# A two-expert mixture added up in memory by the scatter itself, gates and residual included

## The chip, the cores and the metric

The kernel runs on one core of one Trainium2 chip. The metric is the device time of one execution in microseconds. The profile is of one execution of the same program.

## The reference

There are 2 x 1024 = 2048 tokens of 512 numbers, all fp32. Three layers are applied one after the other, each to a layer norm of the running sum `x`: a mixture of experts, a state-space mixer, and the same mixture of experts again.

```python
x = x + 0.5 * ffn(layernorm(x))      # stage 1
x = x + mixer(layernorm(x))
x = x + 0.5 * ffn(layernorm(x))      # stage 2

# ffn: 8 experts, 2 per token
logits = einsum('td,ed->te', xf, gate_w)
top_w, top_i = top_k(logits, 2)
top_w = softmax(top_w)                       # two gates, together 1
y = einsum('td,edo->eto', xf, expert_w) + expert_b[:, None, :]
out = sum over the two chosen experts of gate * y[expert, token]
```

## The kernel before

**The work.** A token's result needs only two experts, so each mixture sorts its 4096 pairs (token, choice) by expert into 39 *slot tiles* of 128 slots. An expert's last tile is filled up with empty slots. An expert has 465 to 573 pairs and so 4 or 5 tiles: tiles 0 to 35 hold pairs, and 36 to 38 are empty. In stage 1 a new expert begins with tiles 4, 9, 14, 18, 23, 27 and 31, in stage 2 with 5, 10, 14, 18, 23, 27 and 31 (all counted from the inputs).

**Routing.** DVE (VectorE) chooses the two experts of each token (`choose`), and `route` works out each pair's slot, the list `table` of the token that each slot reads, the list `place` of the row that it writes, and `emap`, each tile's expert. ScalarE puts in one exponential for the gates (L587) and DVE forms the gates (L739 to L742).

**One slot tile, `n`.** GpSimd (POOL) issues an indirect DMA, the *gather* (L615), that reads 128 rows of normalised tokens from `xn_rows` in memory. TensorE (PE) transposes them (L530), ScalarE takes the high part out of PSUM (L592), DVE the low part (L753), and PE forms the product in 12 matmuls (L541). DVE adds the expert's bias and leaves the tile in `y_sb` (L762, `result`). POOL issues the second indirect DMA, the *scatter* (L609): row by row into `pair_rows`, a buffer in memory with a row of its own for every pair and for every empty slot.

`xg`, `xg_T`, the PSUM banks and `y_sb` have U = 3 places each, so `result` of tile n waits until the scatter of tile n-3 has landed. Each engine's order is written out by hand. POOL's is: gather n, then scatter n-5.

```python
def scatter(n):
    pool.wait_ge(m.y_ready, m.at(SLOT_STEPS, U + n + 1))
    nc.gpsimd.indirect_dma_start(pair_rows[:, :], ..., m.y_sb[:, n % U, :], None).then_inc(m.y_out[n % U], 16)
```

**The end of a stage.** SP waits for all scatters and reads all 8 MB of pairs back (`pick_up`, L444). `combine` (L784) then makes 32 DVE instructions of them: the residual `xres` plus gate times pair, first choice and second choice for 16 token tiles. In stage 1 DVE also takes the statistics for the next layer norm (L913), and the mixer block begins after it. In stage 2 SP stores the tiles of `xres` as they are done (L481), and the kernel ends.

**The queues around it.** In stage 1 SP stores the split expert weights to memory for stage 2 while the slot tiles run: 16 stores of 1 MB (`keep_experts`, L436). In stage 2 POOL fetches them back (`fetch_expert`, L430), experts 0, 1, 6 and 7 ahead of the slot tiles and experts 2 to 5 after the gathers 2, 4, 6 and 8. `mix_sync` and `last_sync` are SP's orders of the two stages.

## Time and profile before

| | |
|---|---|
| median of 3 runs | 1339.58 us (1339.52 to 1341.41) |
| the profiled execution, its own time | 1342.69 us |
| its span in the profile | 1340.7 us |
| PE busy | 1128.1 us, 84% |
| DVE busy | 1011.1 us, 75% |
| ScalarE busy | 544.9 us, 41% |
| POOL busy | 332.9 us, 25% |
| moved by DMA | 209.15 MB |
| granted TensorE clock, mean | 0.945 of full speed |

Stage 1's slot tiles lie at about 72 to 231 us of the span, the mixer between 272 and about 1125 us, stage 2's slot tiles at 1161 to 1306 us. "Idle before, releaser" in a row tells how long the engine stood still before an instruction and what ended that. "Issue to landing" of a DMA runs from the issuing instruction's start to the semaphore's last increment.

### The profile page before, as it was taken

The page shows a single profiled execution, that of the slowest core. Times are in us where ns is not written, and L with a number is a line of the kernel's source. Part 1 is how long each engine was busy: PE and PEld are TensorE (multiplying, and loading weights), DVE is VectorE, ACT ScalarE, POOL GpSimd, SP SyncE. Part 2 cuts the span into 40 slices and gives each one's busy share as a digit, 9 for nine tenths or more (in the row PEclk, how much of TensorE's full clock was granted, in tenths as well). Part 3 has the DMA queues.
Part 4 walks back from the last instruction along what each step waited for, and adds up shares of the span by engine and source line. Part 5 has one row for each costly group of instructions (what it writes and reads, how often), then busy time and mean ns, then how long its engine had stood idle before and what let it go on. Part 6 is the DMA issues. An engine that isn't in the chain of part 4 may idle for free.

```text
span 1340.7 us, 26540 instructions
## 1 busy us (share of the span) xinstructions
PE 1128.1 (84%) x7827; PEld 906.5 (68%) x7828; DVE 1011.1 (75%) x1620; ACT 544.9 (41%) x1248; POOL 332.9 (25%) x284
## 2 busy tenths in 40 slices
PE   5758997078768999999999999999999997499980
PEld 5636786056647787778777777777787784378860
DVE  6663333898868999998998999999989997533436
ACT  2501111036844655454645555545555455111110
POOL 1034563071001121212112112111121122256640
PEclk9999999588979999999999999999999998699995
DMA  9559654613466342433333433334324325885439
GB/s 356 212 211 409 218 163 134 227 42 110 159 204 153 84 131 80 114 88 113 104 97 94 120 92 97 104 107 110 88 93 122 85 75 193 312 318 164 164 119 374
DMA packets 111936, 209.15 MB, mean 156 GB/s; under 512 B 13710, under 2 KB 40954, under 8 KB 107542
## 3 DMA queue, kind: packets, MB, share of 16 engines
q1 hardware_dynamic: 96832, 150.86, 36.0%
q0 software_dynamic: 14784, 57.68, 12.3%
q8 instruction: 21, 0.34, 0.1%
q14 instruction: 21, 0.17, 0.0%
q10 hardware_dynamic: 278, 0.10, 0.0%
HBM read 145.67 MB, written 62.91 MB: 156 GB/s over the span
## 4 chain that ended last, share of the span: by engine, by line
PE 39%; DVE 24%; issue 9%; DMA 4%; ACT 2%; DVEq 1%; POOL 1%; SPq 0%; ACTq 0%; POOLq 0%
PE bank L1199 10%; PE bank L1105 10%; PE bank L541 7%; DVE x_c L1403 6%; PE bank L1132 3%; DVE x_c L1486 2%; DVE wts L1425 2%; DVE xres L1477 2%; PE bank L1117 2%; PE bank L1068 2%; DVE xres L784 2%; PE bank L1162 1%; PE bank L530 1%; DVE state L1467 1%; DMA pair_rows<-mix_y_sb,mix_place 1%
## 5 line engine op out<-in xcount | busy, mean ns | idle before, releaser
L1105 PE MATMUL bank<-xn_hi,w_hi 128*128 128x512 f32 x512 | 207.7, 406 | 12.8 <-DVE w_lo L1385 12.8
L1105 PE MATMUL bank<-xn_lo,w_hi 128*128 128x512 f32 x512 | 200.8, 392 | 0.0
L1105 PE MATMUL bank<-xn_hi,w_lo 128*128 128x512 f32 x512 | 200.8, 392 | 0.0
L762 DVE TENSOR_TENSOR mix_y_sb<-bank,mix_eb 128x512 f32<-128x512 f32 x78 | 54.0, 692 | 175.2 <-issue 93.4
L1199 PE MATMUL bank<-wo_hi,y_both 128*128 128x512 f32 x512 | 168.5, 400 | 2.2 <-DVE y_both L1399 1.2
L1425 DVE TENSOR_TENSOR_SCAN wts<-a_flat,ident 128x512 f32<-128x512 f32 x128 | 162.1, 1267 | 3.8 <-DMA a_flat<-a_rows 3.8
L1541 POOL TENSOR_TENSOR rs_grp<-v_grp,minus_half 128x4 f32<-128x4 f32 x32 | 69.3, 2167 | 349.2 <-DVE v_grp L1454 349.2
L592 ACT CAST mix_xg_T_hi<-bank 128x512 fp32r<-128x512 f32 x78 | 45.7, 586 | 261.7 <-PE bank L530 261.7
L1403 DVE SCALAR_TENSOR_TENSOR x_c<-x_raw,par,x_c 128x512 f32<-128x512 f32 x192 | 143.4, 761 | 10.7 <-DVE x_c L1403 0.9
L1535 POOL TENSOR_TENSOR c_ring<-c_ring,e_ring 128x512 f32<-128x512 f32 x32 | 56.8, 1775 | 321.8 <-DVE state L1467 164.1
L1105 PEld LDWEIGHTS bank<-xn_hi,w_hi 128*128 128x128 f32 x512 | 96.8, 189 | 38.1 <-DVE w_lo L1385 13.2
L615 POOL DMA_INDIRECT mix_xg<-xn_rows,mix_table x78 | 78.4, 1005 | 148.4 <-DVE mix_place L737 73.0
L1199 PEld LDWEIGHTS bank<-wo_hi,y_both 128*128 128x128 f32 x512 | 97.5, 190 | 23.4 <-DVE y_both L1399 1.6
L1105 PEld LDWEIGHTS bank<-xn_hi,w_lo 128*128 128x128 f32 x512 | 96.7, 189 | 20.8
L1327 ACT ACTIVATE x_tok<-bank,dt_tok 128x64 f32<-128x64 f32 x512 | 108.3, 365 | 5.0 <-PE bank L1117 3.4
L1105 PEld LDWEIGHTS bank<-xn_lo,w_hi 128*128 128x128 f32 x512 | 97.0, 189 | 18.4
L541 PE MATMUL bank<-mix_w_all,mix_xg_T_hi 128*128 x312 | 103.3, 413 | 3.3 <-DVE mix_y_sb L762 2.1
L1199 PE MATMUL bank<-wo_lo,y_both 128*128 128x512 f32 x256 | 100.6, 393 | 0.0
L1477 DVE SCALAR_TENSOR_TENSOR xres<-bank,rs_grp,xres 128x512 f32<-128x512 f32 x128 | 89.7, 742 | 9.7 <-POOL rs_grp L1541 9.7
L609 POOL DMA_INDIRECT pair_rows<-mix_y_sb,mix_place x78 | 77.2, 989 | 64.1 <-DVE mix_y_sb L762 55.9
L1448 DVE TENSOR_TENSOR wts<-wts,g_in 128x1024 f32<-128x1024 f32 x64 | 78.2, 1222 | 5.5 <-DVE b_dec L1437 4.6
L541 PE MATMUL bank<-mix_w_hi,mix_xg_T_hi 128*128 x156 | 65.5, 420 | 10.7 <-issue 10.7
(267 smaller groups left out, 2177.5 us busy)
## 6 DMA issues: line engine op xcount, KB each, us to landing
a_flat<-a_rows SPq DMA_DIRECT2D x128, 256.0 KB, 3.7
w_raw<-in_L_attn_W_in_dram SPq DMA_DIRECT2D x36, 256.0 KB, 3.8
mix_w_raw<-in_L_ffn_expert_w_dram SPq DMA_DIRECT2D x8, 1024.0 KB, 11.8
xn_rows<-mix_xn SPq DMA_DIRECT2D x8, 1024.0 KB, 9.1
w_parts_hi<-mix_w_hi SPq DMA_DIRECT2D x8, 1024.0 KB
w_parts_lo<-mix_w_lo SPq DMA_DIRECT2D x8, 1024.0 KB
...
```

Source lines behind the costliest of these rows:

```text
L541: last = nc.tensor.matmul(out_banks[u][:], m.xg_T[px][:, u, k, :], m.weights(pw, e, k), start=(k == 0 and n == 0), stop=(k == KD - 1 and n ...
L609: nc.gpsimd.indirect_dma_start(pair_rows[:, :], bass.IndirectOffsetOnAxis(m.place[:, n:n + 1], 0), m.y_sb[:, n % U, :], None).then_inc(m.y ...
L615: nc.gpsimd.indirect_dma_start(m.xg[:, n % U, :], None, xn_rows[:, :], bass.IndirectOffsetOnAxis(m.table[:, n:n + 1], 0)).then_inc(m.xg_in ...
L1105: last = nc.tensor.matmul(banks[i % 2][:], w_grp[pw][:, i, k, :], xn[px][:, k, b.tb * BLK:(b.tb + 1) * BLK], start=(k == 0 and n == 0), st ...
L1199: last = nc.tensor.matmul(out_bank(b, i)[:], y_part[py][:, j, i * P:(i + 1) * P], wo[pw][:, j, :], start=(j == 0 and n == 0), stop=(j == C ...
L1327: last = nc.scalar.activation(x_tok[:, c, h * HD:(h + 1) * HD], half_banks[c // 2][:, first:first + HD], ACT.Copy, scale=dt_tok[:, ds(b.gr ...
L1403: ins = nc.vector.scalar_tensor_tensor(dst, src[:, k:k + BLK], w[k], dst, ALU.mult, ALU.add)
L1425: nc.vector.tensor_tensor_scan(wts[:, c, :], a_rep[:, c, :], ident4[:], 0.0, ALU.mult, ALU.add).then_inc(scan_done, 1)
L1448: nc.vector.tensor_tensor(w, w, g, ALU.mult).then_inc(wts_ready, 1)
L1477: nc.vector.scalar_tensor_tensor(row, out_bank(b, i)[:], rs_grp[:, b.par, i:i + 1], row, ALU.mult, ALU.add).then_inc(out_added, 1)
L1535: nc.gpsimd.tensor_tensor(c_ring[:, b.par, :], c_ring[:, b.par, :], e_ring[:, b.par, :], ALU.mult).then_inc(cdec_made, 1)
L1541: nc.gpsimd.tensor_tensor(rs_grp[:, b.par, :], v_grp[:], minus_half[:, 0:QT], ALU.pow).then_inc(rs_ready, 1)
```

## The change

- `pair_rows`, `y_pick`, `combine` and `spare_row` are gone. The scatter now adds (`compute_op=ALU.add`) into the sums themselves: `sum_rows` in stage 1 and the kernel's output in stage 2. Both choices of a token have the same row. An empty slot's row number lies outside, and the bounds check drops it.
- The sums begin with the residual: `begin_sum` stores `xres` there, 4 x 1 MB a stage. Stage 1 reads the 4 MB of sums back into `xres` (`read_back`). Stage 2 reads nothing back and stores nothing more.
- The gates ride with the token: `xn_rows` has rows of 512 + 16 numbers, and `store_tail` stores both gates of each token into columns 512 and 513. The gather brings them, DVE picks the slot's one with `scalar_tensor_tensor` on one column (in `low`), and ScalarE multiplies `y_sb` by it (`scale`) ahead of the scatter. The gates are formed earlier in `route`.
- Two tokens' rows never meet within an expert, but do between experts. So `scale` of an expert's first tile waits for the scatters of the two tiles before it (`earlier_experts`): `first_i` holds 16 there and 0 elsewhere and is added to the value waited for. Tiles 1, 2 and 3 wait for all scatters before them, whatever their expert.
- The gather of tile n waits for DVE's `low` of tile n-3 instead of PE's transpose of it, and the first one also for the gates' store.

```diff
-        pair_rows = nc.dram_tensor("pair_rows", [2 * TOKENS + MAX_SLOT_TILES * P, D], F32)
+        xn_rows = nc.dram_tensor("xn_rows", [TOKENS, ROW], F32)
+        sum_rows = nc.dram_tensor("sum_rows", [TOKENS, D], F32)
+        sums = [sum_rows[:, :], out.rearrange("b l d -> (b l) d")]
...
+        def store_tail(sp, m):
+            sp.wait_ge(m.gate_exp, m.at(2, 2))
+            sp.dma_start(xn_rows[:, D:ROW].rearrange("(t p) c -> p t c", p=P), m.gate_tail[:]).then_inc(tail_stored, 16)
+
+        def read_back(sp, m):
+            all_added(sp, m)
             for q in range(NQ):
...
+                sp.dma_start(xres[:, q * QT:(q + 1) * QT, :], m.sums[q * BLK:(q + 1) * BLK, :].rearrange("(t p) d -> p t d", p=P)
+                             ).then_inc(m.y_in[q], 16)
...
@@ mix_sync
             sp.dma_start(m.eb[:], expert_b.rearrange("e d -> (e d)").partition_broadcast(P)).then_inc(bias_in, 16)
+            store_tail(sp, m)
+            for q in range(NQ):
+                begin_sum(sp, m, q)
             keep_experts(sp, m)
-            pick_up(sp, m)
+            read_back(sp, m)
@@ last_sync
+            sp.wait_ge(out_added, (BLOCKS - 1) * QT)
+            for q in range(NQ - 1):
+                begin_sum(sp, m, q)
...
             sp.wait_ge(out_added, BLOCKS * QT)
             sp.dma_start(m.eb[:], expert_b.rearrange("e d -> (e d)").partition_broadcast(P)).then_inc(bias_in, 16)
+            begin_sum(sp, m, NQ - 1)
+            store_tail(sp, m)
...
-            pick_up(sp, m)
...
+            all_added(sp, m)
@@ expert_scalar
+            def scale(i, u):
+                act.wait_ge(m.y_ready, m.at(SLOT_STEPS, U + i * U + u + 1))
+                nc.scalar.activation(m.y_sb[:, u, :], m.y_sb[:, u, :], ACT.Copy, scale=m.slot_gate[:, u:u + 1]).then_inc(m.y_scaled, 1)
+
+            def earlier_experts(i, u):
+                later = None
+                for d in range(1, U):
+                    v, turns = (u - d) % U, i + (u - d) // U
+                    if isinstance(turns, int) and turns < 0:
+                        continue
+                    if isinstance(turns, int) and turns == 0:
+                        act.wait_ge(m.y_out[v], m.y_out_before + 16)
+                        continue
+                    if later is None:
+                        later = act.value_load(m.first_i[0:1, ds(i * U + u, 1)], min_val=0, max_val=16)
+                    act.wait_ge(m.y_out[v], later + (turns * 16 + m.y_out_before))
...
+                    high(i + (u + 2) // U, (u + 2) % U)
+                    earlier_experts(i, u)
+                    scale(i, u)
@@ expert_pool
             def scatter(n):
-                pool.wait_ge(m.y_ready, m.at(SLOT_STEPS, U + n + 1))
-                nc.gpsimd.indirect_dma_start(pair_rows[:, :], bass.IndirectOffsetOnAxis(m.place[:, n:n + 1], 0), m.y_sb[:, n % U, :], None
-                                             ).then_inc(m.y_out[n % U], 16)
+                pool.wait_ge(m.y_scaled, m.at(MAX_SLOT_TILES, n + 1))
+                if n == 0:
+                    pool.wait_ge(sums_begun, 64 if m is mixes[0] else 64 + 64)
+                nc.gpsimd.indirect_dma_start(m.sums, bass.IndirectOffsetOnAxis(m.place[:, n:n + 1], 0), m.y_sb[:, n % U, :], None,
+                                             compute_op=ALU.add, bounds_check=TOKENS - 1, oob_is_err=False).then_inc(m.y_out[n % U], 16)
 
             pool.wait_ge(m.table_ready, m.at(2, 1))
+            pool.wait_ge(tail_stored, 16 if m is mixes[0] else 32)
             for n in range(MAX_SLOT_TILES):
-                pool.wait_ge(m.turned, m.at(SLOT_STEPS, n + 1))
+                pool.wait_ge(m.xg_ready, m.at(SLOT_STEPS, n + 1))
@@ route
+            dve.wait_ge(m.gate_exp, m.at(2, 1))
+            st.did(nc.vector.tensor_scalar(m.gate_e[:, 2, :], m.gate_e[:, 1, :], 1.0, None, ALU.add))
             for j in range(2):
                 st.did(nc.vector.tensor_tensor(m.one_hot[:, j, :, :], m.one_hot[:, j, :, :], m.rank[:], ALU.mult))
...
+            nc.vector.scalar_tensor_tensor(m.gate_tail[:, :, 1], m.gate_e[:, 0, :], 0.5, m.gate_e[:, 1, :], ALU.mult, ALU.mult
+                                           ).then_inc(m.gate_exp, 1)
@@ low
+                nc.vector.scalar_tensor_tensor(m.slot_gate[:, u:u + 1], m.xg[:, u, D + 1:D + 2], m.not_second[:, ds(i * U + u, 1)],
+                                               m.xg[:, u, D:D + 1], ALU.add, ALU.min)
```

**ScalarE's order in a stage.** The first list is ScalarE in the kernel before, from the exponential on; the loop over the slot tiles holds three takes of the high part and nothing else.

```order
L587 ACTIVATE mix_gate_e<-mix_gate_e 128x16
L588 UNCONDITIONAL_BRANCH
L588 ISA
L591 REGISTER_ALU
L592 CAST mix_xg_T_hi<-bank 128x512
L590 REGISTER_ALU
L591 REGISTER_ALU
L592 CAST mix_xg_T_hi<-bank 128x512
L590 REGISTER_ALU
L591 REGISTER_ALU
L592 CAST mix_xg_T_hi<-bank 128x512
```

The second is ScalarE in the changed kernel at the same place, the first tiles written out ahead of the loop:

```order
L602 ACTIVATE mix_gate_e<-mix_gate_e 128x16
L607 CAST mix_xg_T_hi<-bank 128x512 x3
L611 ACTIVATE mix_y_sb<-mix_y_sb,mix_slot_gate 128x512
L607 CAST mix_xg_T_hi<-bank 128x512
L611 ACTIVATE mix_y_sb<-mix_y_sb,mix_slot_gate 128x512
L607 CAST mix_xg_T_hi<-bank 128x512
L611 ACTIVATE mix_y_sb<-mix_y_sb,mix_slot_gate 128x512
L607 CAST mix_xg_T_hi<-bank 128x512
L611 ACTIVATE mix_y_sb<-mix_y_sb,mix_slot_gate 128x512
L607 CAST mix_xg_T_hi<-bank 128x512
L623 TENSOR_LOAD mix_first_i
```

The high parts now run two tiles ahead (three at the start), and each tile's scaling stands between the high part of tile n+2 and that of tile n+3. `TENSOR_LOAD` is the read of `first_i`.

**DVE's order in `route`.** Before, the gates are formed at the end of the routing, behind `place`:

```order
L735 SCALAR_TENSOR_TENSOR mix_taken<-mix_taken,spare_row 128x39
L736 SCALAR_TENSOR_TENSOR mix_taken<-mix_taken 128x39
L737 TENSOR_TENSOR mix_place<-mix_taken 128x39
L739 TENSOR_SCALAR mix_gate_e<-mix_gate_e 128x16
L740 RECIPROCAL mix_gate_e<-mix_gate_e 128x16
L741 TENSOR_SCALAR mix_gates<-mix_gate_e 128x16
L742 SCALAR_TENSOR_TENSOR mix_gates<-mix_gate_e 128x16
```

In the changed kernel DVE waits for ScalarE's exponential right behind the ranks:

```order
L751 TENSOR_TENSOR mix_rank<-bank,mix_bounds 128x128
L754 TENSOR_SCALAR mix_gate_e<-mix_gate_e 128x16
L756 TENSOR_TENSOR mix_one_hot<-mix_one_hot,mix_rank 128x128 x2
L758 RECIPROCAL mix_gate_e<-mix_gate_e 128x16
L760 TENSOR_REDUCE mix_slot_f<-mix_one_hot 128x16 x2
L762 CAST mix_slot_i<-mix_slot_f 128x32
L763 TENSOR_SCALAR mix_gate_tail<-mix_gate_e 128x16
L764 SCALAR_TENSOR_TENSOR mix_gate_tail<-mix_gate_e 128x16
```

The four gate instructions moved ahead of the slot table's building.

**SP's order in stage 2.** Before, the stores of the normalised rows and the load of the biases are the last ahead of the reading back:

```order
L470 DMA xn_rows<-mix_xn 128x4x512 x4
L473 DMA mix_eb<-in_L_ffn_expert_b_dram 128x4096
L444 DMA mix_y_pick<-pair_rows 128x4x512 x8
L481 DMA out_dram<-xres 128x4x512 x3
L481 DMA out_dram<-xres 128x512 x4
```

In the changed kernel:

```order
L456 DMA out_dram<-xres 128x4x512 x3
L488 DMA xn_rows<-mix_xn 128x4x512 x4
L491 DMA mix_eb<-in_L_ffn_expert_b_dram 128x4096
L456 DMA out_dram<-xres 128x4x512
L447 DMA xn_rows<-mix_gate_tail 128x16x16
```

Three quarters of the sums go ahead of the rows, and the last quarter and the gates' store go behind the biases.

## Rows read from the trace of the kernel before

**Rows 1.** Windows of stage 1: busy by engine, granted clock, DMA share, GB/s.

```profile
85.00:142.00 57.00, 46.88 (x211) 36.57 (x212) 16.63 (x26) 7.61 (x13) 23.87 (x25) 1.00 1.00 399
150.00:226.00 76.00, 76.00 (x378) 62.52 (x376) 30.34 (x47) 13.49 (x23) 42.71 (x44) 1.00 0.46 152
```

**Rows 2.** Timeline of one slot tile, stage 1: start us, us, engine, line, operation.

```profile
204.69 0.59 ACT L592 CAST mix_xg_T_hi<-bank 128x512 fp32r<-128x512 f32 x1 [2.60 <-PE bank L530]
...
205.00 0.69 DVE L762 TENSOR_TENSOR mix_y_sb<-bank,mix_eb 128x512 f32<-128x512 f32 x1 [1.55 <-PE bank L541]
205.60 0.68 DVE L753 TENSOR_TENSOR mix_xg_T_lo<-bank,mix_xg_T_hi 128x512 fp32r<-128x512 f32 x1
...
206.13 0.99 POOL L609 DMA_INDIRECT pair_rows<-mix_y_sb,mix_place  x1 [0.30 <-issue]
...
207.18 0.60 PE L530 MATMUL bank<-ident,mix_xg 128*128 128x128 f32 x4
```

**Rows 3.** Timeline of the end of stage 1: SP, DVE and POOL.

```profile
230.63 12.56 SPq L444 DMA_DIRECT2D mix_w_raw<-pair_rows  x8
...
267.92 2.47 DVE L913 BATCH_NORM_STATS2 tile_stats<-xres 128x6 f32<-128x512 f32 x4
...
272.40 4.02 POOL L2089 TENSOR_TENSOR rstd<-var_eps,minus_half 128x4 f32<-128x4 f32 x4 [43.61 <-POOLq L943]
```

**Rows 4.** Timeline of the end of stage 2, to the kernel's last instruction.

```profile
1302.78 0.97 POOL L609 DMA_INDIRECT pair_rows<-mix_y_sb,mix_place  x1 [2.37 <-DVE mix_y_sb L762]
1305.58 12.75 SPq L444 DMA_DIRECT2D mix_y_pick<-pair_rows  x8
1313.68 21.79 DVE L784 SCALAR_TENSOR_TENSOR xres<-mix_y_pick,mix_gates,xres 128x512 f32<-128x512 f32 x32 [11.18 <-DMA mix_y_pick<-pair_rows]
```

**Rows 5.** The view of tile xres, its loads of 2.7 to 3.4 us: issue to landing.

```profile
DMA to landing us min/median/max: 10.3/11.4/12.5
```

**Rows 6.** The view of tile mix_y_sb, scatters of 85 to 115, then 170 to 200 us.

```profile
DMA to landing us min/median/max: 9.0/10.0/10.6
...
DMA to landing us min/median/max: 2.8/2.9/3.0
```

**Rows 7.** The view of xn_rows, gathers of 170 to 200 us.

```profile
DMA to landing us min/median/max: 3.3/3.4/3.4
```

**Rows 8.** Timeline of stage 1: first scatter, and the product of tile 13.

```profile
95.03 1.01 POOL L609 DMA_INDIRECT pair_rows<-mix_y_sb,mix_place  x1 [1.41 <-DVE mix_y_sb L762]
...
143.31 0.49 PE L541 MATMUL bank<-mix_w_hi,mix_xg_T_hi 128*128 x1 [0.98 <-issue]
```

**Rows 9.** Groups by form: ScalarE, SBUF to SBUF, factor per partition.

```profile
L1701 ACT ACTIVATE mix_xn<-xres,var_eps,rstd 128x512 f32<-128x512 f32 x12 | 9.9, 832 | 10.2 <-POOL var_eps L1792 10.2
```

**Rows 10.** Timeline of DVE and ScalarE in the routing of stage 1.

```profile
59.19 0.49 DVE L698 TENSOR_TENSOR mix_one_hot<-mix_one_hot,mix_rank 128x128 f32<-128x128 f32 x2
...
61.68 0.21 ACT L587 ACTIVATE mix_gate_e<-mix_gate_e 128x16 f32<-128x16 f32 x1
```

**Rows 11.** The view of DMA issues: two stores of 512 byte pieces.

```profile
b_rows<-b_stage SPq DMA_DIRECT2D x8, 256.0 KB, 4.1
...
a_rows<-e_ring SPq DMA_DIRECT2D x4, 64.0 KB, 1.7
```

**Rows 12.** Start of stage 2: timeline, landing of mix_eb, chain of waits.

```profile
1138.32 5.25 SPq L473 DMA_DIRECT2D mix_eb<-in_L_ffn_expert_b_dram  x1
...
DMA to landing us min/median/max: 19.9/19.9/19.9
...
1161.14 1.07 POOL L615 DMA_INDIRECT mix_xg<-xn_rows,mix_table  x1 [27.20 <-DVE mix_place L737]
1175.51 1.02 POOL L609 DMA_INDIRECT pair_rows<-mix_y_sb,mix_place  x1 [0.30 <-issue]
...
1198.35 2.75 PE bank L541 x12
```

**Rows 13.** The view of tile mix_y_sb, scatters of 1180 to 1200 us.

```profile
DMA to landing us min/median/max: 2.9/7.7/11.1
```

More of the change, by code:

```diff
@@ L476, in last_sync @@
                 sp.sem_inc(w_ready, 2 * UNIT)
-            pick_up(sp, m)
-            ends = [QT, 2 * QT, 3 * QT] + list(range(3 * QT + 1, NT + 1))
-            for a, e in zip([0] + ends, ends):
-                sp.wait_ge(m.picked, e)
-                sp.dma_start(out_rows[:, a:e, :], xres[:, a:e, :]).then_inc(all_stored, 16)
-            sp.wait_ge(all_stored, 16 * len(ends))
+            all_added(sp, m)
         def mix_tensor(pe, m, after_ranks=None):
@@ new lines, in expert_scalar @@
+            high(0, 0)
+            high(0, 1)
+            act.wait_ge(m.table_ready, m.at(2, 2))
+            for i in range(2):
+                for u in range(U):
+                    high(i + (u + 2) // U, (u + 2) % U)
+                    earlier_experts(i, u)
+                    scale(i, u)
+            with act.Fori(2, SLOT_LOOPS - 1) as i:
+                for u in range(U):
+                    high(i + (u + 2) // U, (u + 2) % U)
+                    earlier_experts(i, u)
+                    scale(i, u)
@@ L594, in w_low @@
+            n = SLOT_LOOPS - 1
+            for u in range(U):
+                if u + 2 < U:
+                    high(n, u + 2)
+                earlier_experts(n, u)
+                scale(n, u)
         def w_low(engine, m, e):
@@ L776, in expert_vector @@
                 result(n, u)
-        def combine(dve, st, m, q):
-            dve.wait_ge(m.y_in[q], m.y_in_before + 32)
-            for j in range(2):
-                for t in range(q * QT, (q + 1) * QT):
-                    ins = nc.vector.scalar_tensor_tensor(xres[:, t, :], m.y_pick[:, j, t, :], m.gates[:, j, t:t + 1], xres[:, t, :],
-                                                         ALU.mult, ALU.add)
-                    if j == 0:
-                        st.did(ins)
-                    else:
-                        ins.then_inc(m.picked, 1)
-                if j == 0:
-                    st.wait()
         phase = ExitStack()
@@ L2081, in _ @@
             last_vector(dve, st)
-            for q in range(NQ):
-                combine(dve, st, mx, q)
         @block2.gpsimd
```

80 lines of the change are left out of this document (39 added, 41 removed).

## The prediction

> **What bounds the kernel now.** The change touches only the two expert stages, so I read those. The windows come first. From 150 to 226 us, in stage 1, PE is busy all of the time and the DMA engines 46% [rows 1]: a tile costs what PE needs for it. From 85 to 142 us the DMA engines are at 1.00, since the 16 MB of split weights leave then, and PE is at 46.88 of 57 us. There the landing of the scatter sets the pace: 9.0 to 10.6 us, against 2.8 to 3.0 in the quiet part [rows 6], and with three places in `y_sb` that makes a tile every 4.2 to 4.4 us. From the product of tile 13 at 143.31 us [rows 8] it is 3.17 us a tile.
>
> The other two stretches to see are the ends. In stage 1 SP begins to read the pairs back at 230.63, and the mixer's first instruction stands at 272.40 [rows 3]: 41.8 us with PE idle. In stage 2 the read-back begins at 1305.58 [rows 4] and the span ends at 1340.7: 35.1 us. Both are a load of 8 MB and 32 combining instructions of DVE, 21.79 us from first to last.
>
> **What is removed.** The end of stage 1 keeps a load, of 4 MB. The kernel's first loads have the same shape: four of 1 MB, the last of which lands at most 12.5 us after its issue [rows 5], and three issues of 0.4 us go before it. Behind it stand the last four statistics (2.47 us from 267.92) and the 2.0 us from their end to 272.40 [rows 3]. That makes 18.2 us, and the scaling puts 1.0 ahead of the last scatter. Gain: 41.8 - 18.2 - 1.0 = 22.6 us. The end of stage 2 loses everything but the last scatter: 35.1 - 1.0 for the scaling - 0.6 for the block's end = 33.5 us. Together **56.1 us**.
>
> **What is added: the first tiles wait for each other.** Tiles 1, 2 and 3 wait for all scatters before them, and in stage 1 tile 4 begins an expert and does too. From a landing to the next scatter's start lie the scaling (0.83 us from SBUF to SBUF [rows 9]) and two hand-overs, together 1.2 us.
>
> The price hangs on one unknown: how much later a scatter lands that has to read the rows, add and write them. I call it d. Nothing in the trace adds in memory. From below, d is 0: the rows and their number are the same, and the 11% of empty slots in tiles 0 to 35 are dropped. From above, a gather and a scatter are done one after the other, 3.3 + 2.9 us, so d is 3.3 [rows 6, 7]. In between: reading from memory instead of SBUF costs the gather 0.4 to 0.5 us over the scatter [rows 6, 7], and carrying the rows a second time costs their engines' time again. A pair of gather and scatter takes 0.46 x 3.17 = 1.5 us [rows 1], one of them 0.8. I take d = 0.5 + 0.8 = **1.3**, as both are copies of rows measured here, and a landing of 2.9 + 1.3 = 4.2 us in the quiet part.
>
> The Trainium skill says on this (Collectives: The Full Stack, The bandwidth ceiling) that a reduction by DMA is slow for its two source reads, not for the addition. By that alone d would be the 0.8 of the second read, and the sum below 8 us lower.
>
> *Stage 1.* The exponential is a new wait of DVE's: it ends at 61.89 because ScalarE is still splitting weights, and DVE is ready for it at 59.19 [rows 10]. All that follows moves by 2.8 us. Scatter 0 then starts at 95.03 [rows 8] + 2.8 + 1.0 = 98.8. Each of the next takes 10.0 + 1.3 + 1.2 = 12.5 us, so scatter 3 starts at 136.3. The weights are out at about 141 us (the same bytes at 399 GB/s [rows 1], begun 2.8 us later, with fewer tiles beside them), so it lands at about 143.5, and scatter 4 starts at 144.7. PE can't be more than two tiles ahead, as ScalarE takes the high part of tile 7 behind the scaling of tile 4: high part 0.6, low part 0.7 with hand-overs, and product 7 starts 1.6 us later at 146.3. Product 13 follows at 146.3 + 6 x 3.17 = 165.3, against 143.31 [rows 8]. Loss: 22.0 us, the exponential within it.
>
> *Stage 2.* The first gather, at 1161.14 [rows 12], now waits for the gates' store. That stands behind the biases on SP's queue, issued at 1138.32 and landed 19.9 us later [rows 12], and behind 1 MB of sums (2.6 us): 1160.8. Its own time is unknown: 2048 pieces of 64 bytes. Two stores of 512 byte pieces took 1.7 us (128 pieces) and 4.1 us (512) [rows 11]. By bytes it would be 1.7 us, by pieces 1.7 + 1920 x 0.00625 = 13.7. Its pieces are an eighth as large, so I stay nearer to the first and take 6: landed at 1166.8, and everything moves by 5.9 us. The Trainium skill has (DMA: Bandwidth & Descriptors, Specifications) that pieces under 512 bytes are read, changed and written. By that the store goes by pieces, and stage 2 loses 8 us more.
>
> Scatter 0 starts at 1175.51 [rows 12] + 5.9 + 1.0 = 1182.4. With the fetches of weights beside them scatters landed in 7.7 us [rows 13], so the next two take 7.7 + 1.3 + 1.2 = 10.2 each and the third 4.2 + 1.2 = 5.4: scatter 3 starts at 1208.2. Product 6 follows 1.6 us later, product 7 at 1213.0, against 1198.35 [rows 12]. Loss: 14.7 us.
>
> **What is added: the later changes of expert.** In the quiet part a tile's result starts at 205.00 and its scatter at 206.13 [rows 2]. Now the scaling ends at 206.7, but POOL takes the gather first (it waits for the low part, done at 206.28), so the scatter starts at 207.7. With a landing of L, ScalarE scales the next tile, if it begins an expert, from 207.8 + L. The high part of the tile three further on stands behind that: 0.8 for the scaling, 0.7 for the high part and 1.2 for the low part with their hand-overs put its product at 210.5 + L. It is due two tiles behind the product that follows the transposes of 207.18 [rows 2], so at 207.5 + 2 x 3.17 = 213.9. Nothing is lost up to L = 3.4, and beyond it every us is lost by PE once. At 4.2 that is 0.8 us, for six experts in stage 1 and seven in stage 2: 4.8 + 5.6 = 10.4 us.
>
> Costed at nothing: the stores of the sums. In stage 1 they are 4 MB, 10.5 us at 399 GB/s [rows 1], issued with the gates at about 65 us, and only the first scatter waits for them, at 98.8; DVE's last split of weights covers them. In stage 2 three of the four go ahead of the stores of tokens, when SP's queue is otherwise empty. If that cover were gone they would cost up to 10.5 and 7.9 us. DVE's one-column instruction (0.1 us a tile) fits into its idle 1.5 us [rows 2], and ScalarE's scaling into its 2.6. POOL's two issues take 2 x 1.0 + 2 x 0.3 = 2.6 of 3.17 us.
>
> **The sum.** -56.1 + 22.0 + 14.7 + 10.4 = -9.0 us. It is made against the profiled execution's 1342.69, which is 3.1 above the median; from the median of 1339.58 it gives **1330.6 us**. A us of d is worth about 17 us: 3 intervals and 7 changes in stage 2, 6 changes and 1 to 2 us of the first tiles in stage 1, where the end of the weight stores caps them. Under 0.2%, or 2.7 us, counts as no change.
>
> **The rivals.**
>
> *The adding scatter is slow (slower than before).* It lands like gather and scatter in sequence, 6.2 us in the quiet part. For: it is a read that a write has to follow, and nothing here shows them overlapping. Against: the rows are independent, and several are under way. Then every change of expert costs 2.8 us and the first tiles 2 us each more: 17 x 2.0 = 34, so 1365. It decides from a landing of about 4.7 us, where the gain is gone; at 5.3 it gives 1349. Chance 0.21.
>
> *POOL becomes the bound (also slower).* Its issue of an adding scatter has three lists of addresses to write instead of two. At 2.0 instead of 1.0 us POOL needs 3.6 of 3.17 us a tile: 0.4 us for some 60 tiles outside the stretches with slow landings, 25 us, so 1356. Against: the issues of gather and scatter are alike at 1.0. Chance 0.12.
>
> *The adding costs nothing (faster).* With d = 0 the changes of expert are free (-10.4), the first tiles 5 us cheaper: 1315. Chance 0.18.
>
> *No change*, 1337 to 1342: a landing of 4.6 to 4.9, or 4.2 with the gates' store by pieces (+8, 1338). Chance 0.11.
>
> **How the numbers follow.** The forecast has 0.38 for about 1318 to 1337. Faster by over 0.2%: 0.38 + 0.18 = 0.56; within: 0.11; slower: 0.33. Their own range is 1314 to 1337; for 8 in 10 it has to take in most of the slow cases, up to 1362.
>
> **What would show it.** Per step: the mixer's first instruction about 17 us after SP's read-back is issued; nothing but a landing behind the last scatter; four scatters in stage 1 some 12.5 us apart from 98 us on; ScalarE waiting for a scatter at each new expert, and PE losing about 0.8 us three tiles later; the first gather of stage 2 waiting for the gates' store by about 6 us. Scatter landings over 5 us in the quiet part, or POOL issues well over 1.0 us, would make the forecast wrong, and landings at 3 us would make it too small.

## The result and the profile after

The changed kernel takes **1375.45 us** (median of 4 runs, 1373.80 to 1379.30) against 1340.49 for the kernel before: ratio 1.0262, 95% interval [1.0236, 1.0288], slower by 35 us. I had forecast 1330.6. The profiled execution spans 1377.5 us, before 1340.7: 36.8 us to explain.

From here on L663 is the adding scatter, L670 the gather, L611 ScalarE's scaling, L823 DVE's result (`y_sb`), L607 and L814 high and low part, L447 the gates' store, L452 the read-back.

The windows come first, of the same stretches of stage 1 as in [rows 1] (the second is longer, as the stage is). Columns: stretch, us, busy of PE, PEld, DVE, ACT, POOL, granted clock, DMA share, GB/s.

```profile
85.00:142.00 57.00, 32.35 (x110) 24.87 (x111) 11.96 (x22) 6.92 (x12) 13.16 (x11) 0.79 0.92 349
150.00:250.00 100.00, 88.48 (x407) 70.00 (x405) 35.24 (x73) 30.39 (x49) 63.39 (x50) 0.95 0.69 128
```

In the quiet stretch PE was busy without a gap at clock 1.00. Now it is idle for 11.5 of 100 us. Its 407 instructions take 0.217 us each, against 76.00 / 378 = 0.201, another 6.6 us; 3.8 of these lie behind two waits, where the granted clock is at half. The DMA engines go from 0.46 to 0.69 busy for fewer tiles.

The view of DMA issues, same stretch (count, median us from issue to landing), and a POOL scatter of the timeline (start, duration) stand for POOL's and the queue's prices:

```profile
sum_rows<-mix_y_sb,mix_place POOLq DMA_INDIRECT x25, 5.0
mix_xg<-xn_rows,mix_table POOLq DMA_INDIRECT x25, 4.3
```

```profile
155.40 1.59 POOL L663 DMA_INDIRECT sum_rows<-mix_y_sb,mix_place  x1 [0.30 <-issue]
157.30 0.99 POOL L670 DMA_INDIRECT mix_xg<-xn_rows,mix_table  x1 [0.30 <-issue]
```

The scatter lands in 5.0 us where it took 2.9 [rows 6], and the gather beside it in 4.3 where it took 3.4 [rows 7]. The issue takes 1.59 us where it took 0.99 [rows 2]: 1.59 + 0.30 + 0.99 + 0.30 = 3.18 us a tile, as long as PE's 3.17. POOL has no slack left.

A change of expert, timeline of tiles 17 to 20:

```profile
187.87 0.69 DVE L823 TENSOR_TENSOR mix_y_sb<-bank,mix_eb 128x512 f32<-128x512 f32 x1 [2.61 <-DMA sum_rows<-mix_y_sb,mix_place]
...
191.68 1.59 POOL L663 DMA_INDIRECT sum_rows<-mix_y_sb,mix_place  x1 [0.30 <-issue]
...
197.45 0.72 ACT L611 ACTIVATE mix_y_sb<-mix_y_sb,mix_slot_gate 128x512 f32<-128x512 f32 x1 [6.37 <-DMA sum_rows<-mix_y_sb,mix_place]
...
198.08 0.56 ACT L607 CAST mix_xg_T_hi<-bank 128x512 fp32r<-128x512 f32 x1
...
198.92 0.68 DVE L814 TENSOR_TENSOR mix_xg_T_lo<-bank,mix_xg_T_hi 128x512 fp32r<-128x512 f32 x1
198.98 1.59 POOL L663 DMA_INDIRECT sum_rows<-mix_y_sb,mix_place  x1 [4.09 <-ACT mix_y_sb L611]
...
199.80 0.69 DVE L823 TENSOR_TENSOR mix_y_sb<-bank,mix_eb 128x512 f32<-128x512 f32 x1 [0.20 <-issue]
...
200.59 0.79 PE L556 MATMUL bank<-mix_w_hi,mix_xg_T_hi 128*128 x1 [2.13 <-DVE mix_y_sb L823]
```

Tile 17's result begins at 187.87, its scatter only at 191.68, 3.8 us later: POOL is behind and can't catch up. ScalarE may scale tile 18 when that has landed, at 197.45, 6.37 us idle. The scatter of tile 18 follows at 198.98, 7.3 us behind the last one. PE's next product waits for the high part, the low part and a result behind them, until 200.59. Then this, PE after the change at tile 9:

```profile
160.25 0.60 PE L545 MATMUL bank<-ident,mix_xg 128*128 128x128 f32 x4
164.32 0.79 PE L556 MATMUL bank<-mix_w_hi,mix_xg_T_hi 128*128 x1 [3.47 <-DVE mix_y_sb L823]
164.91 0.63 PE L556 MATMUL bank<-mix_w_lo,mix_xg_T_hi 128*128 x1
165.34 0.63 PE L556 MATMUL bank<-mix_w_hi,mix_xg_T_lo 128*128 x1
...
169.60 0.64 PE L545 MATMUL bank<-ident,mix_xg 128*128 128x128 f32 x4
```

The window of that product, and the longest of the other gaps before 250 us:

```profile
164.30:169.60 5.30, 5.28 (x12) 4.04 (x13) 0.60 (x1) 0.71 (x1) 4.14 (x4) 0.50 0.85 137
```

```profile
235.40 0.50 PE L556 MATMUL bank<-mix_w_hi,mix_xg_T_hi 128*128 x1 [2.69 <-DVE mix_y_sb L823]
```

After 3.47 us of idleness the matmuls start 0.43 us apart instead of 0.23, at a granted clock of 0.50: the product takes 5.3 us (164.32 to 169.60) instead of 2.9. That wait costs PE its length and 2.4 us more. Not every wait does so: behind the gap of 2.69 us the clock is 1.00. From tile 9 to the end of stage 1's tiles there are four gaps over 2 us, of which three (3.47, 2.13 and 2.80 us) are followed by matmuls at half the clock, for 2.4, 1.4 and 1.2 us.

The end of stage 1, which answers to [rows 3]:

```profile
272.92 1.55 POOL L663 DMA_INDIRECT sum_rows<-mix_y_sb,mix_place  x1 [1.27 <-ACT mix_y_sb L611]
275.72 2.38 SPq L452 DMA_DIRECT2D xres<-sum_rows  x4
...
289.52 2.47 DVE L956 BATCH_NORM_STATS2 tile_stats<-xres 128x6 f32<-128x512 f32 x4 [0.15 <-DMA xres<-sum_rows]
...
294.00 4.02 POOL L2131 TENSOR_TENSOR rstd<-var_eps,minus_half 128x4 f32<-128x4 f32 x4 [19.52 <-POOLq L986]
```

From the read-back to the mixer's first instruction it is 18.3 us, against 41.8 before. The start and the end of stage 2, which answer to [rows 12] and [rows 4]:

```profile
1167.14 5.61 SPq L491 DMA_DIRECT2D mix_eb<-in_L_ffn_expert_b_dram  x1
...
1179.32 0.36 SPq L447 DMA_DIRECT2D xn_rows<-mix_gate_tail  x1
...
1193.18 1.06 POOL L670 DMA_INDIRECT mix_xg<-xn_rows,mix_table  x1 [30.45 <-DMA xn_rows<-mix_gate_tail]
...
1208.90 1.65 POOL L663 DMA_INDIRECT out_dram<-mix_y_sb,mix_place  x1 [0.30 <-issue]
...
1368.62 1.55 POOL L663 DMA_INDIRECT out_dram<-mix_y_sb,mix_place  x1 [1.32 <-ACT mix_y_sb L611]
```

The last scatter starts 8.9 us before the end of the span, against 37.9 before. Cut at the first and the last scatter of each stage, the mixer's first instruction and the issue of stage 2's biases, the 36.8 us are these (the forecast's terms, put to the same cuts, beside them):

| part | before | after | difference | forecast |
|---|---|---|---|---|
| start to first scatter | 95.0 | 100.1 | +5.0 | +3.8 |
| tiles of stage 1 | 132.8 | 172.9 | +40.1 | +24.0 |
| last scatter to mixer | 44.6 | 21.1 | -23.5 | -23.6 |
| mixer to biases | 865.9 | 873.1 | +7.2 | 0 |
| biases to first scatter | 37.2 | 41.8 | +4.6 | +6.9 |
| tiles of stage 2 | 127.3 | 159.7 | +32.4 | +14.4 |
| last scatter to end | 37.9 | 8.9 | -29.0 | -34.5 |

The ends gave 52 us. The tiles took 72, where I had 38. What makes tiles cost so much is what the experiments are about. Below, "the tiles of stage 1" is always the time from the first to the last scatter of that stage in the run's trace; two kernels that differ in nothing there can differ by 4 us in it. Kernels whose stage 2 has other tokens are compared in stage 1; where their stage 2 is given all the same, its experts differ, and it only supports stage 1.

### The profile page after: what moved, and what is told of

Its sections match the earlier page's. It is cut to its first block, busy times and chain, and to the rows that moved or that the text cites. A ratio compares the mean times of both kernels' runs of the same rounds, so it can differ in the third digit from the quotient of the medians.

```text
span 1377.5 us, 27202 instructions
## 1 busy us (share of the span) xinstructions
PE 1158.5 (84%) x7827; PEld 925.2 (67%) x7828; DVE 980.3 (71%) x1636; ACT 596.3 (43%) x1327; POOL 371.3 (27%) x283
## 3 DMA queue, kind: packets, MB, share of 16 engines
q0 software_dynamic: 19776, 54.67, 17.8%
## 4 chain that ended last, share of the span: by engine, by line
PE 33%; DVE 20%; issue 11%; DMA 7%; ACT 3%; POOL 2%; DVEq 1%; ACTq 0%; POOLq 0%; SPq 0%
PE bank L1242 11%; PE bank L1148 9%; DVE x_c L1446 6%; DMA out_dram<-mix_y_sb,mix_place 4%; PE bank L1175 3%; DVE x_c L1529 2%; PE bank L556 2%; DVE xres L1520 2%; PE bank L1111 2%; DVE wts L1468 2%; PE bank L1205 2%; PE bank L1160 2%; POOL mix_xg L670 1%; POOL out_dram L663 1%; DMA xn_rows<-mix_gate_tail 1%
## 5 line engine op out<-in xcount | busy, mean ns | idle before, releaser
L1148 PE MATMUL bank<-xn_hi,w_hi 128*128 128x512 f32 x512 | 208.6, 408 | 12.8 <-DVE w_lo L1428 12.8
L823 DVE TENSOR_TENSOR mix_y_sb<-bank,mix_eb 128x512 f32<-128x512 f32 x78 | 54.0, 692 | 165.8 <-PE bank L556 64.2
L1468 DVE TENSOR_TENSOR_SCAN wts<-a_flat,ident 128x512 f32<-128x512 f32 x128 | 157.7, 1233 | 3.5 <-DMA a_flat<-a_rows 3.5
L1584 POOL TENSOR_TENSOR rs_grp<-v_grp,minus_half 128x4 f32<-128x4 f32 x32 | 60.9, 1903 | 347.4 <-DVE v_grp L1497 347.4
L1446 DVE SCALAR_TENSOR_TENSOR x_c<-x_raw,par,x_c 128x512 f32<-128x512 f32 x192 | 143.4, 760 | 11.6 <-DVE x_c L1446 1.1
L556 PE MATMUL bank<-mix_w_all,mix_xg_T_hi 128*128 x312 | 108.7, 432 | 25.1 <-DVE mix_xg_T_lo L814 10.7
L611 ACT ACTIVATE mix_y_sb<-mix_y_sb,mix_slot_gate 128x512 f32<-128x512 f32 x78 | 56.4, 723 | 163.1 <-DMA sum_rows<-mix_y_sb,mix_place 72.2
L1148 PEld LDWEIGHTS bank<-xn_hi,w_hi 128*128 128x128 f32 x512 | 97.5, 190 | 38.2 <-DVE w_lo L1428 13.2
L670 POOL DMA_INDIRECT mix_xg<-xn_rows,mix_table x78 | 79.7, 1021 | 130.3 <-DVEq L807 51.5
L607 ACT CAST mix_xg_T_hi<-bank 128x512 fp32r<-128x512 f32 x78 | 45.1, 578 | 140.6 <-PE bank L545 140.5
L556 PE MATMUL bank<-mix_w_hi,mix_xg_T_hi 128*128 x156 | 71.4, 457 | 36.5 <-issue 20.2
L556 PEld LDWEIGHTS bank<-mix_w_all,mix_xg_T_hi 128*128 128x128 f32 x312 | 61.0, 204 | 41.1 <-issue 29.7
```

The lines of the kernel that those rows point to most:

```text
L556: last = nc.tensor.matmul(out_banks[u][:], m.xg_T[px][:, u, k, :], m.weights(pw, e, k), start=(k == 0 and n == 0), stop=(k == KD - 1 and n ...
L611: nc.scalar.activation(m.y_sb[:, u, :], m.y_sb[:, u, :], ACT.Copy, scale=m.slot_gate[:, u:u + 1]).then_inc(m.y_scaled, 1)
L670: nc.gpsimd.indirect_dma_start(m.xg[:, n % U, :], None, xn_rows[:, :], bass.IndirectOffsetOnAxis(m.table[:, n:n + 1], 0)).then_inc(m.xg_in ...
L823: nc.vector.tensor_tensor(m.y_sb[:, u, :], out_banks[u][:], m.eb[:, ds(e * (D // UNIT), D)], ALU.add).then_inc(m.y_ready, 1)
L1148: last = nc.tensor.matmul(banks[i % 2][:], w_grp[pw][:, i, k, :], xn[px][:, k, b.tb * BLK:(b.tb + 1) * BLK], start=(k == 0 and n == 0), st ...
L1446: ins = nc.vector.scalar_tensor_tensor(dst, src[:, k:k + BLK], w[k], dst, ALU.mult, ALU.add)
```

## The experiments

**Waits without additions, additions without waits.** My first theory, A, had three parts that multiply: POOL's issue leaves it no slack, so each later change of expert costs its whole wait, and PE's clock falls behind it. The rival, B: only the landings count.

e1_write, the addition taken out:

```
-  compute_op=ALU.add, bounds_check=TOKENS - 1, oob_is_err=False)
+  bounds_check=TOKENS - 1, oob_is_err=False)
```

> The changed kernel with its scatter writing instead of adding; the waits, the scaling and the bounds check stay. It leaves out the addition, so the tokens of stage 2 and their experts differ. Theory A (three things multiply: POOL's issue of 1.59 us leaves it no slack at 3.18 us a tile, each later change of expert then costs its whole wait, and PE's clock falls behind it): if the addition makes the issue long, it falls back to 1.0 us, the landing to 3 to 3.5 us, and each of about 13 changes costs under 0.5 us instead of 3.5: about 1330 us. If the bounds check makes the issue long, it stays at 1.59, a change still costs 4.8 - 3.2 = 1.6 us, and the kernel stands at 1350. Theory B (only the landings matter, the issue doesn't): 1330 either way, whatever POOL's issue is.

Measured: **1326.36 us**, ratio to before 0.9894 [0.9873, 0.9914]. Both theories had said 1330 for this case, so it doesn't choose between them. The tiles of stage 1 take 147.0 us. POOL's issue is 1.01 us with the bounds check still there, so it is the addition that makes it long:

```profile
L663 POOL DMA_INDIRECT sum_rows<-mix_y_sb,mix_place x39 | 39.4, 1011 | 54.3 <-ACT mix_y_sb L611 47.3 <-issue 7.0
```

e2_no_waits, rows of their own:

```
+  pair_rows = nc.dram_tensor("pair_rows", [2 * TOKENS, D], F32)
-  earlier_experts(i, u)
-  nc.gpsimd.indirect_dma_start(m.sums, ...
+  nc.gpsimd.indirect_dma_start(pair_rows[:, :], ...   # bounds 2 * TOKENS - 1
```

> The changed kernel with no wait between experts: its adding scatters go to rows of their own, 4096 of them, with the bounds check, so nothing has to be waited for. The sums keep the residual alone, so this leaves the experts' results out, and the tokens of stage 2 and their experts differ. Theory A: without waits POOL's 3.18 us a tile is no loss of note against PE's 3.17, the clock stays up, and what is left of the loss is the gates' store (8.6 us), the exponential (2.8) and the scaling: before's 1340 - 51 (both ends as measured in the changed kernel) + 15, about 1305 us. Theory C (POOL's issue alone, as the bound, makes the loss, waits or not): 1345 or more.

Measured: **1325.51 us**, 0.9886 [0.9865, 0.9908]; 20 us above what A said and 20 below C. The tiles of stage 1 take 145.6 us. Windows of 150 to 250 us, first of the run that writes, then of this one:

```profile
150.00:250.00 100.00, 93.62 (x454) 75.23 (x453) 41.40 (x86) 37.24 (x58) 55.29 (x56) 0.99 0.43 134
```

```profile
150.00:250.00 100.00, 91.14 (x435) 72.30 (x434) 39.40 (x83) 36.30 (x55) 70.39 (x54) 0.98 0.73 129
```

POOL's 56 and 54 issues are 28 and 27 tiles. A plain tile occupies the DMA engines for 0.43 x 100 / 28 = 1.5 us, an adding one for 0.73 x 100 / 27 = 2.7 us, at nearly the same bytes per second. The landing is 5.0 us here too (DMA issues of the same stretch):

```profile
pair_rows<-mix_y_sb,mix_place POOLq DMA_INDIRECT x30, 5.0
```

So the two parts, by the tiles of stage 1: waits alone +14.2 us over the 132.8 before, additions alone +12.8, both +40.1. Together they cost 13 us more than their sum. In stage 2 (whose tokens differ in these two) it is +8.7, +7.6 and +32.4, 16 more than the sum. So each of them alone takes 20 to 23 us of the 52 gained at the ends, and the excess of about 29 us is most of the 35 by which the kernel lost. Where it arises shows when stage 1 is cut at the scatter of tile 13. Up to there it is +13.1 for the waits, +8.9 for the additions and +23.6 for both, nearly the sum. From there on, in the quiet part, it is +1.1, +3.9 and +16.5: 11.5 of the 13 us are there.

**Is it the bounds check, is it the first tiles?** e4_no_bounds:

```
+  sum_rows = nc.dram_tensor("sum_rows", [TOKENS + MAX_SLOT_TILES * P, D], F32)
+  in_bounds = dict(bounds_check=..., oob_is_err=False) if m is mixes[1] else {}
```

> The changed kernel with no bounds check in stage 1, where the empty slots go to spare rows behind the sums, and stage 2 as it was. If the check makes the issue long: POOL's issue in stage 1 falls from 1.59 to about 1.0 us, POOL has 0.6 us of slack a tile again, and by theory A 7 changes cost 1.7 instead of 3.5 us each: 1362 us. If the addition makes it: the issue stays at 1.59 and the time at 1375. By theory B the time stays at 1375 either way.

Measured: 1380.06 us, 1.0295 [1.0276, 1.0314]. The groups of POOL show the same issue with and without the check (count | busy, mean ns):

```profile
L665 POOL DMA_INDIRECT sum_rows<-mix_y_sb,mix_place x39 | 61.9, 1586 | 63.5 <-ACT mix_y_sb L612 56.8 <-issue 6.7
L665 POOL DMA_INDIRECT out_dram<-mix_y_sb,mix_place x39 | 61.8, 1585 | 54.2 <-ACT mix_y_sb L612 46.9 <-issue 7.3
```

The 1.59 us are the addition's. That the kernel is 4.6 us slower than the changed one isn't in the tiles of stage 1 (170.4 us); the tiles of stage 2, where nothing differs, take 163.3 against 159.7.

e3_first_tiles:

```
-  if isinstance(turns, int) and turns == 0:
-      act.wait_ge(m.y_out[v], m.y_out_before + 16)
-      continue
   later = act.value_load(m.first_i[0:1, ds(i * U + u, 1)], ...)
+  if m is mixes[0] and isinstance(turns, int) and turns == 0:
+      act.wait_ge(first_landed, later * (v + 1) + 16)   # SP counts it up
```

> The changed kernel, in which tiles 1, 2 and 3 wait for the scatters before them only where their expert begins there, as later tiles do. Theory A: in stage 1 three intervals of 12 us become 4.3, of which the change at tile 9 takes back some 5 since it now falls beside the weight stores: -18 us; in stage 2 three of 7.3 become 3.6: -10; 1347 us. Rival (the stretch of stage 1 is bound by the 16 MB of weight stores and the tiles just move within it, with a change that costs 12 us wherever it falls there): -5 and -10, 1360 us.

Measured: **1362.44 us**, 1.0164 [1.0138, 1.0189], 13 less than the changed kernel, and near to the rival's 1360. The timeline of stage 1 tells why:

```profile
99.43 1.63 POOL L669 DMA_INDIRECT sum_rows<-mix_y_sb,mix_place  x1 [0.30 <-issue]
110.03 1.58 POOL L669 DMA_INDIRECT sum_rows<-mix_y_sb,mix_place  x1 [7.68 <-ACT mix_y_sb L617]
113.21 1.59 POOL L669 DMA_INDIRECT sum_rows<-mix_y_sb,mix_place  x1 [0.30 <-issue]
116.40 1.59 POOL L669 DMA_INDIRECT sum_rows<-mix_y_sb,mix_place  x1 [0.30 <-issue]
```

Tiles 2 and 3 follow at 3.2 us, but the scatters now share the engines with the weight stores and land in 13.2 us, and tile 4, which begins an expert, waits 17.5 us instead of 6.5. (The 10.6 us ahead of tile 1 are of the edit's own making: SP gives the first credit only behind its issues of the weight stores.) From scatter 0 to scatter 4 it is 34.5 us instead of 42.6: of the 18 us that A expected the stage gets 8.

**Shorter waits.** e5_wait_later:

```
-  earlier_experts(i, u)
   scale(i, u)
+  earlier_experts(i, u)
+  act.sem_inc(may_add, 1)      # POOL waits for y_scaled and for this
```

> The changed kernel, in which ScalarE scales a tile first and waits for the earlier experts' scatters after that; POOL waits for both. At a new expert the next scatter then starts 0.3 to 0.5 us behind the landing instead of 1.2 us behind it. Theory A (with POOL full, what is waited at a change of expert is lost whole): about 1.0 us less at each of 14 changes and 6 first intervals: 20 us less, 1355 us. Theory B (PE runs ahead and hides most of a wait; what is lost is the high part standing behind the scaling): the order of the two on ScalarE is all that changes, so under 5 us less, 1370.

Measured: **1363.31 us**, 1.0163 [1.0140, 1.0186]: 12 less, between the two. The intervals at a change went from 7.3, 5.2, 7.3 us (tiles 9, 14, 18) to 5.7, 4.4, 6.1: they shrink by 0.8 to 1.6 us, as A says, but the time falls by 12 where A had 20. That not all of them are on PE's path would fit, but isn't shown.

e6_heads, two orders changed:

```
-  for e in range(3, NE): w_hi(e)
+  for e in range(3, NE - 1): w_hi(e)
+  gate_exponential(act, m)
+  w_hi(NE - 1)
...
+  store_tail(sp, m)            # ahead of the biases and the last sums
   sp.wait_ge(out_added, BLOCKS * QT)
```

> The changed kernel with its two heads mended: in stage 1 the exponential goes ahead of ScalarE's last splits of weights, in stage 2 the gates' store goes ahead of the biases and of the last part of the sums on SP's queue. If the store is late because 3 MB stand ahead of it (in stage 1, with nothing ahead, it landed in 3.9 us, in stage 2 in 12.9), the first gather of stage 2 waits for the table alone again: 3.7 us less; the exponential gives up to 1.8: 1370 us. If its 2048 small pieces take 12.9 us by themselves when other transfers run: only the 1.8, 1374, and the biases may come late for the first product.

Measured: **1369.10 us**, 1.0216 [1.0183, 1.0248], 6 less. The landing of the gates' store of stage 2, in the changed kernel and here:

```profile
xn_rows<-mix_gate_tail SPq DMA_DIRECT2D x1, 128.0 KB, 12.9
```

```profile
xn_rows<-mix_gate_tail SPq DMA_DIRECT2D x1, 128.0 KB, 5.0
```

The first expectation holds: it was late for what stood ahead of it. The first gather is no longer released by it.

**Is POOL's fullness the cause?** If it is, it must show without additions. e7_before_busy is the kernel before, e9_write_busy the writing kernel e1_write, each with this ahead of the scatter:

```
+  nc.gpsimd.tensor_tensor(unused[:, c:c + 1], ones[:, 0:1], minus_half[:, 0:1], ALU.pow)
```

> The kernel before, with one more POOL instruction ahead of each scatter (a power of one column, estimated at 0.6 us from the rows for 4 and 8 columns), so that POOL has 3.2 to 3.3 us of work a tile as in the changed kernel, with no addition in memory and no wait between experts. If POOL's work a tile is what took the time in the run without waits: 10 us or more above before, 1350 to 1355 (0.2 us a tile in 50 quiet tiles). If it was the load of the adding on the DMA engines: no more than 3 us above before.

Measured: 1341.14 us, 1.0009 [0.9997, 1.0021]. The tiles of stage 1 take 131.9 us.

> The kernel that writes instead of adding (waits kept; it leaves out the addition, so the tokens of stage 2 and their experts differ), with the same POOL instruction of about 0.6 us ahead of each scatter. Its landings stay at those of a plain scatter. Theory A: POOL can't catch up behind a change of expert, so each costs its whole wait, 1.2 to 1.5 us more for 13 of them, and 0.2 us a tile come on top: 1350 us or more against 1326. Theory B (landings alone matter): 1326 to 1332.

Measured: 1329.62 us, 0.9915 [0.9897, 0.9934], 3 above e1_write. The tiles of stage 1 take 147.6 us. The groups of POOL from 150 to 225 us show that POOL was full, and the DMA issues of 150 to 250 us that the landing stayed short:

```profile
L666 POOL DMA_INDIRECT sum_rows<-mix_y_sb,mix_place x23 | 23.9, 1040 | 4.3 <-issue 4.3
L673 POOL DMA_INDIRECT mix_xg<-xn_rows,mix_table x23 | 22.7, 987 | 7.0 <-issue 5.2 <-DVE mix_xg_T_lo L817 1.8
L665 POOL TENSOR_TENSOR unused<-ones,minus_half 128x1 f32<-128x1 f32 x22 | 12.9, 588 | 5.5 <-ACT mix_y_sb L612 5.3
```

```profile
sum_rows<-mix_y_sb,mix_place POOLq DMA_INDIRECT x31, 2.7
```

(1040 + 987 + 588 ns and the gaps between them are 3.1 us a tile.) Theory A as I had it falls: a full POOL alone costs nothing, and a full POOL with the waits costs 3 us, while the landing is 2.7 us. With 5.0 us, in the changed kernel, the intervals at the changes from tile 9 on are 5.2 to 7.3 us instead of 3.9 to 4.4.

**Scatters sooner, and all together.** Theory D: the landing, made long by the load on the DMA engines, and the clock behind it. By it a scatter that POOL issues sooner helps. e10_scatter_sooner:

```
-  if n >= U + 2:
-      scatter(n - U - 2)
+  if n >= U + 1:
+      scatter(n - U - 1)
```

> The changed kernel with POOL's scatter one gather earlier (the scatter of a tile follows the gather of four tiles on, not of five). POOL's work stays the same. Theory A (POOL full) has fallen, and in its place stands theory D: the adding scatter takes the DMA engines 1.2 us more a tile and lands in 5.0 us, POOL starts it 2 us later than it could, and what PE waits behind it at a change of expert sends its clock down for a product (2.4 us). By D the scatter starts 1.3 us or more sooner behind its result, a change of expert costs 2 to 3 us less, and 14 of them give 30 us: 1345. Rival E: the gather behind a waiting scatter now comes late for PE, which waits for it instead: 1370 to 1380.

Measured: **1384.65 us**, 1.0322 [1.0299, 1.0344], 9 more. The waits of 150 to 250 us have a line that the changed kernel doesn't have there (us, times, longest):

```profile
PE bank L545 <- DMA mix_xg<-xn_rows,mix_table: 6.8, 5, 2.2
```

Rival E had the direction right, though its range ended at 1380: a gather behind a scatter that waits comes late, and PE waits for that.

e8_all (the edits of e3, e5 and e6) and e11_all_sooner (those and e10's):

> The changed kernel with the three edits of before together: first tiles wait only where their expert begins, the wait behind the scaling, both heads mended. If they add up (13 + 12 + 6 us), 1344 us. If those that bear on the same scatters overlap (the first intervals, which the wait behind the scaling shortened too): 1350.

Measured: **1345.57 us**, 1.0033 [1.0009, 1.0056]. The three add up, nearly: 13 + 12 + 6 apart, 30 together.

> All four edits: the three of the run before and the scatter one gather earlier. Theory D: 1344 - 25, about 1320 us, under the kernel before, since a wait of 2 us less at each change is nearly all of what is left of it. Rival E: no better than the three alone, 1344 to 1350.

Measured: 1359.94 us, 1.0139 [1.0094, 1.0185]: 14 more than without the earlier scatter, which is worse there too.

**Work taken off POOL, additions and waits kept.** e13_no_gather:

```
-  nc.gpsimd.indirect_dma_start(m.xg[:, n % U, :], None, xn_rows[:, :], ...
+  pool.dma_start(m.xg[:, n % U, :], xn_rows[n % NT * P:(n % NT + 1) * P, :])
```

> The changed kernel, in which POOL loads each tile's rows with one plain transfer of 128 rows in their order instead of gathering them (it leaves out the gather: the products are of other tokens, and the experts of stage 2 differ; the adding scatters, their places and all waits stay as they are). POOL's work a tile falls from 3.2 to about 2.5 us. Theory F (backlog: the adding scatter's landing of 5.0 us is the size of the loss, and a full POOL hands each wait on, since a scatter stands 4 to 5 us behind its result instead of 1 to 2): the scatter follows its result by 2 us in the quiet part, intervals behind a change fall under 3.2 us again, and stage 1's tiles take 15 us less (158 instead of 173). Theory D alone (the DMA engines' load makes it all, POOL's time nothing): the tiles of stage 1 stay at 170 us or more if the landing stays at 5.0.

Measured: **1357.24 us**, 1.0126 [1.0097, 1.0155], 18 less than the changed kernel. The tiles of stage 1 take 161.6 us, 11 less. DMA issues of 150 to 250 us, the window, and POOL behind the change at tile 18:

```profile
mix_xg<-xn_rows POOLq DMA_DIRECT2D x27, 264.0 KB, 4.7
sum_rows<-mix_y_sb,mix_place POOLq DMA_INDIRECT x28, 5.1
```

```profile
150.00:250.00 100.00, 91.93 (x442) 72.98 (x441) 40.01 (x85) 35.29 (x57) 60.36 (x55) 1.00 0.74 139
```

```profile
193.02 1.59 POOL L663 DMA_INDIRECT sum_rows<-mix_y_sb,mix_place  x1 [3.83 <-ACT mix_y_sb L611]
...
195.52 1.60 POOL L663 DMA_INDIRECT sum_rows<-mix_y_sb,mix_place  x1 [0.30 <-issue]
...
198.03 1.60 POOL L663 DMA_INDIRECT sum_rows<-mix_y_sb,mix_place  x1 [0.30 <-issue]
```

The scatters land as late as before and the DMA engines are as busy (0.74), yet the time is nearer to the kernel before: behind a change POOL now issues every 2.5 us and is level again after three tiles, and the clock of the stretch is 1.00. D alone falls with that. Theory F stands: the long landing makes the wait, and a POOL without slack keeps all that follows behind by it until the next change, so that nothing is hidden. e9_write_busy shows one half of it (full POOL, short landing: 3 us), this run the other (POOL with 0.7 us of slack, long landing: 18 us back), and the changed kernel has both. The size is only in part accounted for: in the quiet part of stage 1, behind tile 13, the tiles take 9.5 us more than in the kernel before, against 16.5 in the changed one and 5.0 for the two parts apart. So 7 of the 11.5 us of excess go away, 2 to 3 of them since no wait is followed by a product at half the clock; what makes the last 4.5 isn't shown.

**One stage alone.** e14_hybrid has stage 1 of the kernel before, and stage 2 with the adding scatter and the edits of e8:

```
+  if m is mixes[0]:
+      pool.wait_ge(m.y_ready, ...)
+      nc.gpsimd.indirect_dma_start(pair_rows[:, :], ...)
+      return
```

> Stage 1 as in the kernel before (pairs, combined by DVE), stage 2 as in the kernel with all three mended parts (adding scatter, first tiles waiting only at a new expert, the wait behind the scaling, the gates' store ahead). In the profiled kernel with all three the mixer began 9.4 us later than in the kernel before, and the rest took 6.3 us less. If the stages are independent: 1340 - 6, about 1334 us. If the 6.3 were a difference of two single executions' mixers, 1340.

Measured: **1336.21 us** (12 runs), 0.9969 [0.9956, 0.9982], 4 us under the kernel before and the only version here with the reference's whole computation that beats both. Its stage 2 pays since the end there gives 29 us for tiles that take 148.9 us (first scatter at 1176.86, last at 1325.74, 8.9 before the end), 11 less than the change had them and 21.6 more than the kernel before. (The expectation misreads one figure: in the trace of e8_all the mixer begins at 280.0, which is 7.6 us later than in the kernel before and not 9.4, and the rest took 4.5 us less, which gives 1335.5.)

## Why the prediction was wrong

The direction was wrong, and the time lies 13 us over the range. By its own steps:

*What is removed* was right in stage 1: 18.2 us from read-back to mixer forecast, 18.3 measured. In stage 2 it gave 29.0 of 34.5 us: the 8.9 us from the last scatter's start to the end of the span were counted as 3.4. That scatter landed in 2.7 us, so the term that was mis-sized is the block's end, 6.2 us where the prediction had 0.6.

*The first tiles* came out near their price, in part by luck. Intervals of 12.5, 11.8 and 11.8 us were forecast as 12.5, and scatter 4 starts at 142.66 where I had 144.7; a first scatter 1.3 us later than forecast makes up for part of the shorter intervals. To tile 13 stage 1 loses 23.6 us, 18.0 without the change at tile 9 and a pause of 1.5 us behind it; the forecast had 18.2. In stage 2 it is 7.2 to scatter 7 without the change at tile 5, forecast 7.8, but the three intervals were 8.2, 7.2 and 6.5 us where the prediction had 10.2, 10.2 and 5.4: the steps were off by up to 3 us, and the sum fits by luck.

*The later changes of expert* are the step that failed. I had 0.8 us each, 10.4 in all. By the intervals over 3.2 us they take 4.1, 2.0, 4.1, 2.1, 3.3 and 4.1 us in stage 1 and 2.6 to 4.2 in stage 2: 43 us for 13 of them, and the forecast's error in the two tile phases is 34. Three things in that step were off, and all in one direction:

- The landing. "I take d = 1.3", landing 4.2; it is 5.0. By the step's own formula (nothing up to 3.4, then one for one) that gives 1.6 us a change. The estimate took 0.8 us of engine time for the second trip of the rows; the windows show 1.2, and gathers beside it slow down by 0.9. What I took from the Trainium skill there (Collectives: The Full Stack, The bandwidth ceiling: it is the two source reads that cost) would have given a still smaller d. The direction agrees with the trace, as the engines' time a tile goes from 1.5 to 2.7 us; this size doesn't.
- POOL. "POOL's two issues take 2.6 of 3.17 us" stood among the things costed at nothing, and the rival "POOL becomes the bound" had a chance of 0.12 and a price that only counts POOL's time over PE's. It is 3.18 of 3.17. By that rival's own sum that costs nothing, and alone it does cost nothing (e7_before_busy). But the 0.8 us a change assumed that a wait is caught up before the next one. With no slack it isn't (e13_no_gather).
- The clock. The step priced an idle PE by its idle time. The gaps shown above of 2.1 and 3.5 us are followed by matmuls at half the clock, which costs 1.4 and 2.4 us more; behind tile 9 of stage 1 this comes to 5 us in all. The prediction doesn't speak of it at all.

The rival *adding scatter is slow* had named landings over 4.7 us as its point, and 1349 us at 5.3. Its condition came true with 5.0. Its price did not: by its own terms a landing of 5.0 gives 1344, 31 us short, as it left out the same POOL without slack and the same clock.

*The gates' store* was forecast to hold the first gather by 5.9 us and held it by 3.7 (issue to landing 12.9 us, table ready at 1189.5). The sentence from the Trainium skill (DMA: Bandwidth & Descriptors, Specifications: pieces under 512 bytes are read, changed and written), by which the store goes by pieces and takes 13.7 us, seems to fit the 12.9. e6_heads shows otherwise: the same 2048 pieces land in 5.0 us when nothing stands ahead of them, near to the 6 that I took. (By bytes alone the two stores of [rows 11] give 2.5 us for its 128 KB, where the prediction says 1.7; the 6 does not hang on it.)

*The mixer* took 7.2 us longer with no edit in it. This is hardly chance alone, though each trace is of one execution: from its first instruction to its last update of `xres` it takes 852 to 856 us in the three traces with stage 1 as before (before, e7, e14) and 857 to 865 in the twelve whose stage 1 ends with the new read-back. Block by block, before and after, it is spread over the whole mixer. Its cause was not tried and stays open.
